# One shared pool of seven PSUM banks, and an order of work chosen by looking ahead

## What was changed

The seven banks of `st`, `max` and the full-array steps become one pool. Each step's bank is chosen in the ordering (an already free one, the one freed last, or else the one freed soonest) and each bank has its own pair of semaphores. The ordering changes too. At each point it takes, of each kind of matmul that could start within 800 ns of the best, the first candidate, runs the model on for 12,000 ns from each of them, and keeps the one with the most work per time. The prices of the model change as well: entering "rows" or "full" costs 195 ns and entering "columns" 92 ns in place of 95 ns for any change in the time that the matmul begins. The matmuls themselves, the reductions, exponentials, transfers and the size of `probs` are the same. Core of the diff (empty lines left out):

```diff
-N_ST = 2
-N_SP = 3
-N_MX = 2
+N_BANK = 7
...
+ENTER = {"rows": 195, "full": 195, "columns": 92}
+STALL = 60
 DMA_LATENCY = 2000
+HORIZON = 12000
+PATIENCE = 800
+OTHERS = 0.1
...
-            return [("mtr", slots[s]["n"])] + ([("st", s - N_ST)] if s >= N_ST else []) + ([pv_of[s - N_P]] if s >= N_P else [])
+            return [("mtr", slots[s]["n"])] + ([pv_of[s - N_P]] if s >= N_P else [])
...
-    clock = dict(pe=0, act=0, dve=0, pool=0, dma=0)
-    mode, lanes = "full", [0, 0]
...
+    info = {}
+    def facts(step):
+        if step not in info:
+            pe, after = cost(step, quads)
+            side = None
+            if step[0] == "st":
+                side = half(slots[step[1]]["u"], slots[step[1]]["heads"][0])
+            if step[0] == "max":
+                side = half(quads[step[1]]["u"], quads[step[1]]["items"][step[2]][2][0])
+            shape = "rows" if step[0] in ("st", "max") else "columns" if step[0] == "pv" else "full"
+            info[step] = (needs(step), pe, after, shape, side, takes_buffer(step), due.get(step, (-10**6, 0, 0)), banks_of(step))
+        return info[step]
+    class State:
+        def __init__(self, other=None):
+            self.past = other.past if other else {}
+            self.done = dict(other.done) if other else {}
+            self.heads = list(other.heads) if other else [0] * len(streams)
+            self.stage = list(other.stage) if other else [0] * len(stages)
+            self.chains = [[list(c) for c in a] for a in other.chains] if other else [[] for _ in stages]
+            self.low = list(other.low) if other else []
+            self.held = dict(other.held) if other else {}
+            self.clock = dict(other.clock) if other else dict(pe=0, act=0, dve=0, pool=0, dma=0)
+            self.lanes = list(other.lanes) if other else [0, 0]
+            self.banks = list(other.banks) if other else [None] * N_BANK
+            self.mode = other.mode if other else "full"
+            self.work = other.work if other else 0
+        def at(self, step):
+            return self.done[step] if step in self.done else self.past.get(step)
...
+        def choices(self):
+            out = []
+            for step, home in list(self.firsts()):
+                need, pe, _, shape, side, lock, rank, banks = facts(step)
+                times = [self.at(x) for x in need]
+                if None in times or lock and self.held.get(lock[0]) not in (None, lock[1]):
                     continue
-                start = max(start, done[uses[-N_SP]])
-            if step[0] == "max" and len(maxes) >= N_MX:
-                start = max(start, done[maxes[-N_MX]])
-            key = (max(start, pe_free(step)), due.get(step)) if cost(step, quads)[0] else (max(start, clock["pe"]), (-10**6, 0, 0))
-            if best is None or key < best[0]:
-                best = (key, start, li, step)
-        key, start, li, step = best
-        li.pop(0)
-        order.append(step)
-        lock = takes_buffer(step)
-        if lock:
-            held[lock[0]] = None if lock[2] else lock[1]
-        pe, after = cost(step, quads)
-        t = start
-        if pe:
-            begin = max(start, pe_free(step))
-            mode, t = shape(step), begin + pe
-            if mode == "rows":
-                lanes[lane(step)], clock["pe"] = t, begin + (pe / 2 if step[0] == "st" else 0)
+                start = max(times, default=0)
+                if shape != self.mode:
+                    free, seen = max(self.lanes) + ENTER[shape], max(self.lanes) + MODE
+                else:
+                    free = seen = max(self.clock["pe"], self.lanes[side] if shape == "rows" else max(self.lanes))
+                bank = None
+                if banks:
+                    open_at = [(0 if self.banks[i] is None else self.at(self.banks[i]), i) for i in banks]
+                    open_at = [x for x in open_at if x[0] is not None]
+                    if not open_at:
+                        continue
+                    ready = [x for x in open_at if x[0] <= max(start, seen)]
+                    t, bank = max(ready) if ready else min(open_at)
+                    start = max(start, t)
+                key = (max(start, seen), rank) if pe else (max(start, self.clock["pe"]), (-10**6, 0, 0))
+                out.append((key, start, free, home, step, bank))
+            return out
+        def take(self, choice):
+            _, start, free, home, step, bank = choice
+            _, pe, after, shape, side, lock, _, _ = facts(step)
+            if home[0] == "stream":
+                self.heads[home[1]] += 1
+            elif home[0] == "chain":
+                self.chains[home[1]][home[2]][1] += 1
             else:
+                self.low.remove(step)
+            if lock:
+                self.held[lock[0]] = None if lock[2] else lock[1]
+            t = start
+            if pe:
+                begin = max(start + (STALL if start > free - 100 and shape != "columns" else 0), free)
+                self.mode, t = shape, begin + pe
+                if shape == "rows":
+                    self.lanes[side], self.clock["pe"] = t, begin + (pe / 2 if step[0] == "st" else 0)
+                else:
+                    self.lanes, self.clock["pe"] = [t, t], t
+                self.work += pe / 2 if shape == "rows" else pe
+            for eng, ns in after:
+                t = self.clock[eng] = max(t + HANDOFF, self.clock[eng]) + ns
+                self.work += OTHERS * ns
+            self.done[step] = t + (DMA_LATENCY if step[0] == "kdma" else HANDOFF)
+            if step[0] in LOW:
+                self.low.append(("low", step))
+            if bank is not None:
+                self.banks[bank] = ("low", step) if step[0] in LOW else step
+        def worth(self, choice):
+            ahead = State(self)
+            begin = max(self.lanes)
+            ahead.take(choice)
+            while max(ahead.lanes) < begin + HORIZON:
+                left = ahead.choices()
+                if not left:
+                    break
+                ahead.take(min(left, key=lambda c: c[0]))
+            return (ahead.work - self.work) / (max(ahead.lanes) - begin)
+    state, order, place = State(), [], {}
+    while True:
+        left = state.choices()
+        if not left:
+            return order, place
+        best = min(left, key=lambda c: c[0])
+        if facts(best[4])[1]:
+            first = {}
+            for c in sorted(left, key=lambda c: c[0]):
+                if facts(c[4])[1] and c[0][0] <= best[0][0] + PATIENCE:
+                    first.setdefault(facts(c[4])[3], c)
+            if len(first) > 1:
+                best = max(first.values(), key=state.worth)
+        state.take(best)
+        state.past.update(state.done)
+        state.done = {}
+        order.append(best[4])
+        if best[5] is not None:
+            place[best[4]] = best[5]
...
+BANKED = SPARE | {"st", "max"}
...
-                        if s >= N_ST:
-                            pe.wait_ge(S["probs_ready"], slot_value("probs_ready", s - N_ST))
+                        bank, full = take(step)
                         kr = chunk_rows(a["nk"], c)
                         for i, h in enumerate(sl["heads"]):
-                            mm = pe.matmul(st_ps[s % N_ST][0:kr, i * a["nq"]:(i + 1) * a["nq"]],
+                            mm = pe.matmul(bank[0:kr, i * a["nq"]:(i + 1) * a["nq"]],
                                            key_op(n, h)[:, c * P:c * P + kr], query_rows(u, b, h),
                                            start=True, stop=True)
-                        mm.then_inc(S["scores_full"], 1)
+                        mm.then_inc(full, 1)
...
-                        o = value["max_full", step] - 1
-                        if o >= N_MX:
-                            pe.wait_ge(S["max_taken"], o - N_MX + 1)
+                        bank, full = take(step)
                         tt = 0 if t == TQ else t
                         for j, h in enumerate(heads):
-                            mm = pe.matmul(mx_ps[o % N_MX][0:rows, j * a["nk"]:(j + 1) * a["nk"]],
+                            mm = pe.matmul(bank[0:rows, j * a["nk"]:(j + 1) * a["nk"]],
                                            query_rows(u, b, h)[:, tt * P:tt * P + rows], key_op(n, h)[:, 0:a["nk"]],
                                            start=True, stop=True)
-                        mm.then_inc(S["max_full"], 1)
+                        mm.then_inc(full, 1)
...
-                        act.wait_ge(S["scores_full"], s + 1)
+                        bank, free = filled(act, step)
...
```

More of the change, by code:

```diff
@@ L261, in plan @@
         put(s, -1, ("st", s))
-    order = simulate(quads, slots, due, stages)
-    return order, quads, slots
+    order, place = simulate(quads, slots, due, stages)
+    return order, place, quads, slots
 def takes_buffer(step):
@@ L313, in cost @@
         rows = a["hpm"] * nk
-        return 4 + 0.45 * rows, [("dve", 60 + 1.05 * rows)]
```

(103 more changed lines are left out.)

6 lines of the change are left out of this document (3 added, 3 removed).

## The program it belongs to

```python
def attention(x, ctx, Wq, Wk, Wv, Wo, heads):        # every attention below
    q, k, v = x @ Wq, ctx @ Wk, ctx @ Wv               # split into heads
    p = softmax(einsum("bhqd,bhkd->bhqk", q, k) * dh ** -0.5)
    return einsum("bhqk,bhkd->bhqd", p, v) @ Wo        # heads merged again

# x (4, 256, 160), ctx (4, 512, 96), all float32
x = x + attention(x, ctx, L0...)                       # 20 heads of 8, 512 keys
x = block(x, ctx, L1...)
x = x + enc_and_ca(x, ctx, L2...)                      # 8 heads of 20, 508 encoder keys, and
                                                       # 96 rows of queries over the 256 rows of x
x = block(x, ctx, L3...)

def block(x, ctx, w):
    h = layernorm(x); x = x + attention(h, h, q1, k1, v1, o1)     # 20 heads of 8, 256 keys
    h = layernorm(x); x = x + attention(h, ctx, q2, k2, v2, o2)   # 20 heads of 8, 512 keys
    h = layernorm(x) @ ff_w1; a, g = split(h)                     # 2 x 640 columns
    return x + (a * gelu(g)) @ ff_w2
```

## The kernel as it stood

| what | before |
|---|---|
| time, median of 3 runs | 985.93 us |
| profiled execution, its time / its span | 983.24 / 981.3 us |
| granted TensorE clock, mean | 0.979 |
| TensorE busy | 941.1 us (96%), 7810 matmuls |
| VectorE busy | 680.4 us (69%) |
| ScalarE busy | 673.5 us (69%) |
| GpSimd busy | 55.2 us (6%) |
| chain that ended last | PE 88%, DVE 5%, ACT 3%, issue 3% |

### One profiled run, no edit

How to read it: one execution, slowest core, us unless ns; L and a number is a source line. 1 busy time by engine, 2 the same in 40 slices (tenths; PEclk the granted TensorE clock), 3 DMA queues, 4 the chain that set the end, 5 groups by cost and what they waited for, 6 DMA issues and landing times.

```text
span 981.3 us, 21209 instructions
## 1 busy us (share of the span) xinstructions
PE 941.1 (96%) x7810; PEld 617.5 (63%) x7810; DVE 680.4 (69%) x1607; ACT 673.5 (69%) x1423; POOL 55.2 (6%) x92
## 2 busy tenths in 40 slices
PE   8999999999999999999999999999999999999987
PEld 5655655565666566676667766665666666665635
DVE  3788787877877766757575677677687874757632
ACT  7677776776776776767676677576687775765642
POOL 2000000000000000000000000000001000010100
PEclk9999999999999999999999999999999998997979
DMA  8111111010111101011000300001011101101000
GB/s 281 33 40 27 34 34 33 18 28 23 29 39 32 35 17 28 12 43 23 12 1 2 118 1 1 23 20 25 23 34 33 39 17 35 28 17 46 2 18 7
DMA packets 25964, 32.21 MB, mean 33 GB/s; under 512 B 9220, under 2 KB 17416, under 8 KB 25608
## 3 DMA queue, kind: packets, MB, share of 16 engines
q1 hardware_dynamic: 25864, 30.86, 12.3%
HBM read 9.21 MB, written 0.66 MB: 10 GB/s over the span
## 4 chain that ended last, share of the span: by engine, by line
PE 88%; DVE 5%; ACT 3%; issue 3%; DMA 0%; SPq 0%; POOLq 0%; ACTq 0%; POOL 0%; DVEq 0%
PE pv_ps L947 19%; PE mx_ps L909 16%; PE st_ps L887 13%; PE sp_ps L861 8%; PE sp_ps L862 7%; PE sp_ps L994 5%; PE sp_ps L923 4%; PE sp_ps L974 4%; PE sp_ps L1067 3%; PE sp_ps L1055 3%; DVE mx L1366 3%; PE sp_ps L1111 2%; ACT probs L1196 1%; PE sp_ps L1013 1%; PE sp_ps L1078 1%
## 5 line engine op out<-in xcount | busy, mean ns | idle before, releaser
L1366 DVE TENSOR_REDUCE mx<-mx_ps 128x1 f32<-128x512 f32 (+3 forms) x720 | 465.6, 684 | 144.4 <-PE mx_ps L909 141.9
L1196 ACT ACTIVATE probs<-st_ps 128x512 f32<-128x512 f32 x736 | 395.2, 587 | 143.0 <-PE st_ps L887 136.8
L909 PE MATMUL mx_ps<-ring,qT 64*128 64x512 f32 (+1 forms) x800 | 218.2, 427 | 11.8 <-issue 6.6
L947 PE MATMUL pv_ps<-probs,v 128*9 128x256 f32 (+2 forms) x2944 | 221.2, 385 | 1.2 <-ACT oT L1205 0.7
L887 PE MATMUL st_ps<-qT,ring 64*128 64x256 f32 x1280 | 208.7, 308 | 6.3 <-ACT probs L1196 3.1
L887 PEld LDWEIGHTS st_ps<-qT,ring 64*128 64x128 f32 x1280 | 151.6, 190 | 48.2 <-ACT probs L1196 30.1
L909 PEld LDWEIGHTS mx_ps<-ring,qT 64*128 64x128 f32 x800 | 101.6, 187 | 107.4 <-DVE mx L1366 53.1
L947 PEld LDWEIGHTS pv_ps<-probs,v 128*9 128x9 f32 (+2 forms) x2944 | 50.4, 90 | 60.9 <-issue 15.3
L1247 ACT ACTIVATE kdense<-sp_ps 128x512 fp32r<-128x512 f32 (+2 forms) x116 | 58.9, 542 | 22.4 <-PE sp_ps L994 21.6
L994 PE MATMUL sp_ps<-identr,ks 128*128 128x128 f32 (+1 forms) x416 | 64.5, 285 | 1.2 <-DVE qs L1332 0.6
L1205 ACT ACTIVATE oT<-pv_ps 128x256 f32<-128x256 f32 x108 | 41.6, 385 | 31.1 <-PE pv_ps L947 30.8
(11 more groups left out here) (178 smaller groups left out, 1082.0 us busy)
## 6 DMA issues: line engine op xcount, KB each, us to landing
ring<-kdense SPq DMA_DIRECT2D x240, 64.0 KB, 2.0
ring<-kdense SPq DMA_DIRECT2D x160, 32.0 KB, 1.8
wb<-in_w_blk SPq DMA_DIRECT2D x2, 2240.0 KB, 8.2
wd<-in_w_down SPq DMA_DIRECT2D x2, 400.0 KB, 8.6
x<-in_x SPq DMA_DIRECT2D x4, 160.0 KB, 4.8
bias<-in_bias SPq DMA_DIRECT2D x1, 640.0 KB
out_rows<-x SPq DMA_DIRECT2D x4, 160.0 KB, 1.9
gate<-in_ctx SPq DMA_DIRECT2D x3, 192.0 KB, 5.0
```

The lines of the kernel that those rows point to most:

```text
L909: mm = pe.matmul(mx_ps[o % N_MX][0:rows, j * a["nk"]:(j + 1) * a["nk"]], query_rows(u, b, h)[:, tt * P:tt * P + rows], key_op(n, h)[:, 0:a ...
L947: mm = pe.matmul(pv_ps[32 * j:32 * j + a["dh"] + 1, 0:a["nq"]], v, probs[0:kr, s % N_P, i * a["nq"]:(i + 1) * a["nq"]], start=(c == 0), st ...
L1196: nc.scalar.activation(probs[0:kr, s % N_P, 0:w], st_ps[s % N_ST][0:kr, 0:w], ACT.Exp, scale=float(a["dh"]) ** -0.5).then_inc(S["probs_rea ...
L1366: nc.vector.tensor_reduce(mx[b][0:rows, t, heads[0]:heads[-1] + 1:heads[-1] - heads[0] or 1], mx_ps[(o - 1) % N_MX][0:rows, 0:a["hpm"] * a ...
```

## A guess before measuring

TensorE was taken to bound the kernel, busy 941 of 981 us. From 985.9 us, less 42 for changes of kind and 8 for better paired halves, plus 5 of waits, came 941 us, between 912 and 968.

## Measured

Run time went down by 5.9%.

The changed kernel takes 925.45 us (median of 4 runs, 922.31 to 933.87) where the kernel before takes 984.55 us: a ratio of 0.9413, 95% interval 0.9345 to 0.9482. The profiled execution took 923.25 us, with a span of 921.3 us and a mean granted clock of 0.998, against 983.24, 981.3 and 0.979 before. The clock was not the same in all four runs of the changed kernel: 0.998, 0.998, 0.994 and, in the slowest (933.87 us), 0.985.

A forecast was written before the change was run, and what follows sets the result against it.

The forecast's parts named there:

- changes of kind: Switches of TensorE between kinds of matmul; 420 fewer at 0.10 us each were to save 42 us.
- better paired row steps: Row matmuls on TensorE leaving one half of the rows idle less often, forecast to save some 8 us.
- new waits: Waits added by burstier work, forecast to cost some 5 us.
- TensorE bounds the kernel, and what can be saved lies inside its busy time: TensorE busy 941 of 981 us, VectorE and ScalarE at 69%; the changes between matmul kinds are not useful time.
- A change of kind costs about 0.10 us: On TensorE, matmuls overlap 0.18 us within a kind but 0.07 us where it changes; about 0.10 us lost each time.
- About 40% of 1,050 changes will go: Seven shared banks allow four or more row steps, then two or three pv groups: 420 changes fewer, 42 us.
- the strongest rival: TensorE waits 0.684 us for a bank in about 180 larger cycles: 123 us lost, 1,059 us; slower given 0.05.

## Afterwards

### Why the prediction was right, and which of its steps were not

I forecast 941 us, between 912 and 968, from 42 us for changes of kind, 8 us for better paired row steps and 5 us of new waits. The kernel took 925.45 us. Direction and range held; the sum came near in part by luck, since one term was too large, another too small, and a third effect was left out.

**What the gain is.** The main cause: with seven shared banks and the search, TensorE runs its row matmuls (the scores and the maxima) in mixed bursts of five to seven units that the readers keep up with, where two banks per kind had mostly ended them at four. (A burst is a run of matmuls of one kind; a unit is one matmul of 512 columns or two of 256.) The row bursts took 342.8 us of the trace before and 295.9 us after, 47 of the 60 us. With the search and pool kept and bursts held to four steps the kernel took 961.7 us, and the span at full clock rose by 27.8 us, of the 41 us that the change had saved there. The other 13 us did not hang on long bursts. The traces put them in the row bursts too (23 us less there, 10 us more in the full-array work): 18 of the bursts before ran past four units and stalled, at 0.327 us a unit, some 14 us more than at the pace of the kernel with short bursts; what part the shared banks and what part the search has in that was not tested. Neither half of the change gives the gain alone: pool without search 990.6 us, search with the banks tied to their kinds 976.3 us, both 925.45 us. The model's new prices were in all three, and were not tried alone.

**"TensorE bounds the kernel, and what can be saved lies inside its busy time."** Right. Its idle time was 40.2 us before and 41.1 us after; the busy time fell by 61 us, at 96% busy in both. The Trainium skill, "Trainium Kernel Development and Optimization", section Performance Expectations, calls matmul busy time a bad metric for how close a kernel is to roofline, because matmuls are pipelined; this trace agrees, with 96% at 981.3 and at 921.3 us.

**"A change of kind costs about 0.10 us."** Too small for rows. Fitted over the bursts of the changed kernel, a row burst costs 0.167 us beside its units (known to some 0.03 us) and a pv burst 0.121 us, while a full-array burst has no fixed price of its own (the fit gives -0.04 us). The kernel before bears the row price out in its short bursts: two units took 0.438 us and four 0.675 us in the median, which leaves 0.20 us beside the units. A fit over all its row bursts gives no such price, as the longer ones had stalled. The Trainium skill, "TensorEngine Tiling (Array Packing)", Key Properties, says that changing the tiling mode, not just the tile, drains TensorE. The traces agree in that row and pv bursts each have a fixed price, 0.167 and 0.121 us; that it is the drain, no run here shows.

**"About 40% of 1,050 changes will go, since the pool lets bursts grow and the search rewards that."** Wrong in size and in its reason. The order had 957 changes and 211 went (22%). The plain rule on the same pool drops 394 and is slower than before; the search puts 183 of them back. By the fitted prices the 91 row bursts and 82 pv bursts that went are worth 91 x 0.167 + 82 x 0.121 = 25 us of my 42, an estimate.

**"Some 8 us from better paired halves."** Mis-sized, and better named a matter of pace. At full speed rows and pv together took 47.1 us less (38.2 and 8.9) and the full-array work 5.9 us more, so 41 us in all; less the 25 of the prices, 16 us is left for the pace of the row units. This split is only as good as the fitted prices: with bursts held to four steps they gave 28 us more, and 27.8 came, but 15 us of it in the row bursts where the prices put 22. The same row matmuls cost 78 us more with five banks than with seven, in a kernel with fewer changes than before.

**"Some 5 us of new waits."** Idle time rose by 0.9 us. The starvation that I named as the strongest rival is real, but in other kernels: 61.1 us idle for the pool without the search, and a slower pace with five banks. With seven banks and the search it stayed away.

**What no step had: the clock.** It is missing from the sum. At half of full speed (the lower of the two levels, 1.2 for 2.4 GHz) TensorE spent enough of the time before for (1 - 0.979) x 981.3 = 20.6 us, after for 1.8 us: 18.8 of the 60 us. That this formula is fair is seen in 12 runs of the kernel before on one chip: 980.28 us at a clock of 0.981 and 992.25 us at 0.969, so 12.0 us for 12 us more by the formula. Part of it has a cause that was shown. In the order before, three output stores stood in the queue ahead of a key load, TensorE waited 1.37, 2.61 and 2.64 us for it, and 27 us of half speed began 0.5 us after the first wait, in the second and at the end of the third. With the stores moved behind all loads, the kernel before took 966.6 us at a clock of 0.991, which is 11.9 us less of the clock's cost; the same move in the changed kernel did nothing (925.1 us). The Trainium skill, "TensorE: Matmul & The Clock Gate", Part 1, says that the clock is gated by how busy TensorE has recently been; that fits the stretches that went with their waits. The new order happens to leave more steps between a store and the next load, which is luck: neither the model nor my forecast looked at it. The remaining 7 us of the clock's part were not isolated, and the clock is the least steady part of the gain: one of the four runs of the changed kernel had 0.985 and took 933.87 us.

So at full speed the change was worth 41 us where I said 45, and another 19 us came from a clock that I had left out, which carried the time from my 941 us to 925 us.

### What to carry to other kernels

When TensorE is 96% busy with short matmuls of different tilings, divide its timeline into bursts of one kind and look at the time per unit of work in each: here a shortage of buffers showed there (0.253 against 0.185 us a unit with five banks and seven) far more than as idle time. More shared banks helped here only with an order that keeps all readers fed. Fewer changes of kind alone was the wrong target: 563 changes took 990.6 us and 746 took 925.5, and at full clock still 947.3 against 919.5. Before crediting a reordering, compare the granted clock of both traces, and look at what stands in a DMA queue ahead of each load that TensorE waits for.

### What the runs showed that I had not expected

- Long waits took the clock down with them in a kernel that is 96% busy: moving the output stores gave 17 us, of which 7 us was idle time. In the eight traces TensorE, at full clock, waited seven times for 2.2 to 4.9 us, and each time half speed began in the wait or at most 1.2 us after it. Of the waits of 1.4 to 1.7 us at full clock none had a fall behind it (1.47 us in the kernel before, 1.41 and 1.69 in the changed one).
- The clock fell without a long wait too. In the pool without the search it was halved from 292 us on, after a run of maximum steps that ended at VectorE's pace, and its mean was 0.958 in five of six runs (0.963 in the other).
- The pool of five banks was slower (1,020.9 us) than seven banks tied to their kinds (976.3 us), under the same search.
